# Output projection of a Mamba-style mixer: four native fp32 products, or three F32R products of rounded and low parts

## The chip, the cores and the metric

The kernel runs on the eight cores of one Trainium2 chip. Each core takes 8 of the 64 sequences, which is 512 tokens, and computes a whole decoder layer on them; the cores exchange nothing. The metric is the device time of the slowest core in microseconds (us). The engines of a core are TensorE (PE; its weight loads are PEld), VectorE (DVE), ScalarE (ACT), GpSimd (POOL) and SyncE (SP), which issues most of the DMAs.

## The reference

Three blocks follow each other, all in fp32: a Mamba-style mixer, a cross attention with rotary positions, and a feed-forward block with quantized weights. The mixer alone matters here:

```
proj = rms(x) @ in_proj_w.T                   # 256 -> z, xc (3072 each), B, C (128 each), dt (48)
xc = silu(conv4(xc))                          # causal, 4 taps, per channel
h = exp(A*dt)*h + B x;  y = h.C + D*xc        # 48 heads of 64 channels, state 128, 64 steps
y = rms(y) * silu(z)
out = y @ out_proj_w.T                        # 3072 -> 256
return x + out
```

## The kernel before

The order of every engine's work is written out by hand: each engine has one list of instructions and does them in that order, with waits on semaphores between the engines. Within the mixer the 48 heads are taken as 24 pairs of 128 channels (`PAIRS`), and pair k is on five engines at once, in different stages. The 512 tokens are on the free axis, or four tiles of 128 tokens (`TILES`).

On TensorE (lines 572 to 590) an iteration k of the pair loop does, in this order: `gate_in(k)`, the projection of z for this pair (six F32R products of 512 columns into the one bank `b_z`); `scan(k)`, the products with the decay matrices; `initial(k)`, the part of the initial state; `to_tokens(k+1)`, transposes; `conv_in(k+3)`, the projection of xc for a later pair (six F32R products); and `out_proj(k-1)`, which adds the pair before to the output in two banks that gather over all pairs. After pairs 1, 5, 9, 13 and 17 (`batch_after`) four products `difference` for later pairs stand around `out_proj`, two ahead of it and two behind it.

"Three products" is how the kernel does most of its projections: both operands are split into a rounded F32R part (`hi`) and what the rounding left (`lo`), and `three` (line 400) multiplies hi by hi, hi by lo and lo by hi. `out_proj` (line 492) is an exception: it multiplies the fp32 tile `yz` by the fp32 weights `wo_raw` as they are.

ScalarE (lines 890 to 925) does in iteration k: `round_zh(k+1)`, the rounding of a later pair's z weights; `square(k-1)`; `silu_z(k)`, the Silu of z in its bank, which waits for `gate_in(k)`; `round_wx(k+5)`, the rounding of xc weights five pairs ahead; `tokens(k+1)`; `conv(k+3)`. In the iterations named by `W_AT` and `WD_AT` it also rounds weights of the feed-forward block. After pairs 1, 5, 9, 13 and 17 it loads the table with the exponential, makes four `decay` tiles (two at the end of this iteration, two at the start of the next) and loads the Silu table again.

VectorE (lines 1106 to 1146) does `rest_zh(k+1)` (the low part of the z weights), then `ce`, `y` and `yz`, the last of which gates y with Silu(z) and announces it as `gate`; then, in some iterations, the low parts of feed-forward weights; then `taps(k+3)`, the four convolution taps; and in pairs 2 to 5 the rotation of the keys.

GpSimd (lines 1400 to 1416) does:

```
for k in range(PAIRS):
    if k + W_AHEAD < PAIRS:
        rest_wx(k + W_AHEAD)          # W_AHEAD = 5; waits for round_wx(k+5)
    if k + 2 < PAIRS:
        decay_matrix(k + 2)           # additions gd (every fourth time also dd), then e_sb
    if k >= 1:
        sum_squares(k - 1)
```

SP issues the loads in an order of its own (lines 359 to 384). The weights of `out_proj` are loaded into a ring of four buffers (`O_RAW`), each reloaded when its `out_proj` is done (`p_out`); behind each such wait the loads of the next z and xc weights are queued. `yz` has two buffers.

## Time and profile before

| | |
|---|---|
| median of 3 runs | 305.94 us (305.88 to 306.19) |
| the profiled execution | 305.43 us |
| its span on the slowest core (core 7) | 303.6 us |
| spans of the eight cores | 296.3 to 303.6 us |
| TensorE busy | 266.3 us (88%) |
| VectorE busy | 216.4 us (71%) |
| GpSimd busy | 166.4 us (55%) |
| ScalarE busy | 159.3 us (52%) |

The span runs from a core's first instruction to its last; some 1.8 us of the execution lie around it. Times of a row are counted from the start of the span. A busy TensorE is not one at its peak, since the ends of matmuls are modelled and consecutive ones overlap; the distance from start to start is the safer reading. A native fp32 product appears as two matmul records, an F32R product as one. The pair loop lies between about 33 and 209 us of the span.

### The profile page before, as it was taken

Reading aid. Unit: us, or ns where it says so; the run is one execution under the profiler, and the core shown is the slowest. Engines: PE = TensorE matmul, PEld = TensorE weight load, DVE = VectorE, ACT = ScalarE, POOL = GpSimd, SP = SyncE. Lnnn points to the kernel's source line nnn. Section 1 sums busy time; section 2 is a strip of 40 time slices with the busy share of each in tenths; the row PEclk is TensorE's granted clock in tenths of the full one; section 3 lists DMA queues with packets and bytes.
Section 4 is the critical chain, followed back from the end, with each engine's and each line's share of the span. In section 5 each row is a group of like instructions: output and inputs, shape, how many; then the busy total and the mean of one; then the engine's idle time right before and its main releaser. Section 6 shows DMA issues by size and latency. Waiting matters only on the chain.

```text
span 303.6 us, 6107 instructions; the slowest of 8 cores (296.3 to 303.6 us)
## 1 busy us (share of the span) xinstructions
PE 266.3 (88%) x2282; PEld 212.8 (70%) x2282; DVE 216.4 (71%) x381; ACT 159.3 (52%) x288; POOL 166.4 (55%) x157
## 2 busy tenths in 40 slices
PE   0898689979899999999989999799689989899991
PEld 0776556856688768868767788588576766899981
DVE  0689375999889959996998899553875466455463
ACT  2466648634874696478447845223344452724430
POOL 0598924877579839974966599354498000000000
PEclk9999669999999999999999999799979867799997
DMA  5932875555538354341515140000000000000011
GB/s 149 205 97 52 148 153 173 170 124 165 145 71 212 110 158 98 95 137 60 153 56 154 27 138 19 1 3 0 2 0 2 2 0 2 0 2 1 2 36 35
DMA packets 21831, 23.97 MB, mean 79 GB/s; under 512 B 6850, under 2 KB 18886, under 8 KB 21802
## 3 DMA queue, kind: packets, MB, share of 16 engines
q1 hardware_dynamic: 20522, 22.29, 28.4%
q10 hardware_dynamic: 1280, 1.30, 1.7%
q8 instruction: 18, 0.29, 0.4%
q14 instruction: 11, 0.09, 0.1%
HBM read 22.75 MB, written 0.82 MB: 78 GB/s over the span
## 4 chain that ended last, share of the span: by engine, by line
PE 54%; DVE 23%; issue 8%; ACT 6%; DMA 6%; SPq 2%; POOL 1%; POOLq 0%; DVEq 0%; ACTq 0%
PE psum L397 25%; PE psum L499 7%; DVE acc L1077 4%; PE psum L476 4%; PE psum L694 3%; PE psum L705 3%; PE psum L718 2%; DMA ident<-k_ident 2%; PE psum L451 2%; DMA eb<-ec_rows 2%; DVE yz L1127 2%; PE psum L681 2%; DVE y L1119 2%; DVE ce L1113 2%; ACT L922 2%
## 5 line engine op out<-in xcount | busy, mean ns | idle before, releaser
L1077 DVE SCALAR_TENSOR_TENSOR acc<-psum,par,acc 128x504 f32<-128x504 f32 (+2 forms) x72 | 52.7, 732 | 4.2 <-ACT acc L803 2.3
L499 PE MATMUL psum<-wo_raw,yz 128*128 128x256 f32 x192 | 45.3, 379 | 0.0
L397 PE MATMUL psum<-xh,zh 128*128 128x512 f32 x96 | 38.4, 441 | 5.5 <-DVE yz L1127 5.5
L1315 POOL TENSOR_TENSOR wx<-wx_raw,wx 128x256 fp32r<-128x256 f32 x24 | 17.8, 747 | 41.2 <-ACT wx L783 41.1
L499 PEld LDWEIGHTS psum<-wo_raw,yz 128*128 128x128 f32 x192 | 36.2, 189 | 5.6
L1311 POOL TENSOR_TENSOR rl<-rl,mhalf 128x1 f32<-128x1 f32 (+2 forms) x7 | 4.7, 676 | 63.9 <-DVE rl L1175 63.9
L1398 POOL TENSOR_TENSOR ssq<-ssq,sq 128x512 f32<-128x512 f32 x23 | 34.3, 1492 | 9.2 <-ACT sq L878 9.2
L397 PE MATMUL psum<-xh,wx 128*128 128x512 f32 x96 | 36.8, 425 | 1.2 <-DVE acc L1081 1.2
L1331 POOL TENSOR_TENSOR gd<-g_sb,dd 128x512 f32<-128x512 f32 x24 | 34.2, 1427 | 0.5
L1339 POOL TENSOR_TENSOR e_sb<-e_sb,gd 128x512 f32<-128x512 f32 x24 | 32.1, 1336 | 2.7 <-ACT e_sb L795 0.9
L882 ACT ACTIVATE psum<-psum 128x512 f32<-128x512 f32 x24 | 14.0, 582 | 29.1 <-PE psum L397 29.1
L803 ACT ACTIVATE acc<-psum,par 128x512 f32<-128x512 f32 x24 | 18.7, 779 | 19.2 <-PE psum L397 19.1
L1113 DVE TENSOR_TENSOR ce<-psum,eb 128x512 f32<-128x512 f32 x24 | 16.4, 685 | 15.9 <-PE psum L397 10.9
L397 PEld LDWEIGHTS psum<-xh,zh 128*128 128x128 f32 x96 | 19.0, 198 | 11.2 <-issue 7.5
L1085 DVE TENSOR_TENSOR zh<-zr_raw,zh 128x384 fp32r<-128x384 f32 x24 | 18.8, 785 | 10.5 <-ACT zh L789 10.5
L872 ACT ACTIVATE xt<-psum 128x512 f32<-128x512 f32 x24 | 14.3, 594 | 16.9 <-PE psum L451 16.8
L476 PEld LDWEIGHTS psum<-e_sb,xt 64*64 64x64 f32 x768 | 14.5, 145 | 12.0 <-issue 8.8
L397 PEld LDWEIGHTS psum<-xh,wx 128*128 128x128 f32 x96 | 18.6, 194 | 5.2 <-issue 1.4
L397 PE MATMUL psum<-ch,zh 128*128 128x512 f32 x48 | 21.4, 445 | 0.0
L1202 DVE TENSOR_REDUCE mx<-psum 128x8 f32<-128x512 f32 x16 | 10.6, 685 | 14.3 <-PE psum L694 14.1
L476 PE MATMUL psum<-e_sb,xt 64*64 64x64 f32 x768 | 18.0, 236 | 2.9 <-ACT xt L872 2.9
L397 PE MATMUL psum<-xl,zh 128*128 128x512 f32 x48 | 19.7, 410 | 0.0
(183 smaller groups left out, 630.6 us busy)
## 6 DMA issues: line engine op xcount, KB each, us to landing
eb<-ec_rows SPq DMA_DIRECT2D x24, 256.0 KB, 4.2
zr_raw<-zr SPq DMA_DIRECT2D x24, 192.0 KB, 3.4
wx_raw<-wx SPq DMA_DIRECT2D x24, 128.0 KB, 3.6
wo_raw<-wo SPq DMA_DIRECT2D x24, 128.0 KB, 2.2
raw_d<-f_wd SPq DMA_DIRECT2D x3, 256.0 KB, 3.3
raw<-f_wg SPq DMA_DIRECT2D x2, 352.0 KB, 3.2
raw<-f_wu SPq DMA_DIRECT2D x2, 352.0 KB, 5.1
out<-xo SPq DMA_DIRECT2D x4, 128.0 KB, 1.8
```

Of the source, the lines that this page charges most:

```text
L397: last = pe.matmul(into, lhs, rhs, start=i == 0, stop=i == len(parts) - 1)
L476: last = pe.matmul(y_banks[h * HP:(h + 1) * HP, b, t * S:(t + 1) * S], xt[r, k % 2, t, h * HP:(h + 1) * HP], e_sb[r, k % E_RING, h, t], st ...
L499: last = pe.matmul(b_o[t // 2][:, t % 2 * D:(t % 2 + 1) * D], yz[:, k % 2, t * P:(t + 1) * P], wo_raw[:, k % O_RAW], start=k == 0 and t % ...
L803: act.activation(acc[:, k % PRE], x_bank(k), ACT.Identity, scale=par[:, k, C_W + TAPS - 1:C_W + TAPS], bias=par[:, k, C_CB:C_CB + 1]).then ...
L872: act.activation(xt[:, k % 2], b_xt.rearrange("p (t c) -> p t c", c=P), ACT.Silu).then_inc(s["xt"], 1)
L1077: dve.scalar_tensor_tensor(a3[:, :, j:S], x3[:, :, 0:S - j], par[:, k, TAPS - 1 - j:TAPS - j], a3[:, :, j:S], ALU.mult, ALU.add).then_inc( ...
L1085: dve.tensor_tensor(zh[:, k % 2, 1], zr_raw[:, k % Z_RAW], zh[:, k % 2, 0].bitcast(F32), ALU.subtract).then_inc(s["zh_lo"], 1)
L1113: dve.tensor_tensor(ce[:], b_init, eb[:, k // 2 % 2, k % 2], ALU.mult).then_inc(s["ce"], 1)
L1315: pool.tensor_tensor(wx[:, k % X_SPLIT, 1], wx_raw[:, k % X_RAW], wx[:, k % X_SPLIT, 0].bitcast(F32), ALU.subtract).then_inc(s["wx_lo"], 1)
L1331: pool.tensor_tensor(gd[:, k % 2], spread(g_sb[:], 1, 2), spread(dd[:, k % BATCH], 2, TILES), ALU.add).then_inc(s["gd"], 1)
L1339: pool.tensor_tensor(e_sb[:, k % E_RING], e_sb[:, k % E_RING], gd[:, k % 2], ALU.mult).then_inc(s["m"], 1)
L1398: pool.tensor_tensor(ssq[:], ssq[:], sq[:, k % 2], ALU.add).then_inc(s["ssq"], 1)
```

## The change

`out_proj` gets its operands as split pairs. The work of splitting is spread over three engines:

- ScalarE: `round_out(k-1)` in iteration k, between `round_zh(k+1)` and `square(k-1)`. It rounds the output weights of the pair into `woh` (a copy of 128 x 256), once the load has landed and the `out_proj` before is done, and then the gated tile `yz` into `yzh` (128 x 512).
- GpSimd: `rest_wo(k-1)` in iteration k, between `decay_matrix(k+2)` and `sum_squares(k-1)`: the subtraction that gives the low part `wol` (128 x 256).
- VectorE: `rest_yz(k)` in iteration k, behind `taps(k+3)`: the subtraction that gives `yzl` (128 x 512).
- TensorE: `out_proj(k)` waits for `yz_lo` and `wo_lo` in place of `gate` and the load, and does twelve F32R products (four token tiles, three each).
- Buffers: `woh` and `wol` have one each; `yzh` and `yzl` two; `yz` one in place of two; the ring of raw weights has two buffers in place of four, and SP reloads one when `wo_lo` says that it has been split. Two loads of output weights ahead of the pair loop fall away.
- Several semaphores are merged to make room for the four new ones (`a_exp` with `a_neg`, `p_b` and `p_c` to `p_bc`, `xln` and `fln` into `ln`), with the counts adjusted.

```
-X_RAW, X_SPLIT, Z_RAW, O_RAW = 4, 3, 3, 4
+X_RAW, X_SPLIT, Z_RAW, O_RAW = 4, 3, 3, 2
...
+        wol = sb("wol", [P, WO], F32R)
+        woh = sb("woh", [P, WO], F32R)
...
-        yz = sb("yz", [P, 2, T])
+        yz = sb("yz", [P, T])
+        yzl = sb("yzl", [P, 2, T], F32R)
+        yzh = sb("yzh", [P, 2, T], F32R)
...
             def load_wo(k):
                 if k >= O_RAW:
-                    sp.wait_ge(s["p_out"], k - O_RAW + 1)
+                    sp.wait_ge(s["wo_lo"], k - O_RAW + 1)
...
             def out_proj(k):
 
-                pe.wait_ge(s["gate"], k + 1)
-                pe.wait_ge(s[f"wo_in{k % O_RAW}"], 16 * (k // O_RAW + 1))
+                pe.wait_ge(s["yz_lo"], k + 1)
+                pe.wait_ge(s["wo_lo"], k + 1)
                 if k == 0:
                     pe.wait_ge(s["k_raw"], 2)
                 for t in range(TILES):
-                    last = pe.matmul(b_o[t // 2][:, t % 2 * D:(t % 2 + 1) * D], yz[:, k % 2, t * P:(t + 1) * P],
-                                     wo_raw[:, k % O_RAW], start=k == 0 and t % 2 == 0, stop=k == PAIRS - 1,
-                                     skip_group_check=True)
+                    ts = slice(t * P, (t + 1) * P)
+                    for i, (lhs, rhs) in enumerate(three(yzh[:, k % 2, ts], yzl[:, k % 2, ts], woh[:], wol[:])):
+                        last = pe.matmul(b_o[t // 2][:, t % 2 * D:(t % 2 + 1) * D], lhs, rhs,
+                                         start=k == 0 and t % 2 == 0 and i == 0, stop=k == PAIRS - 1 and i == 2,
+                                         skip_group_check=True)
                 last.then_inc(s["p_out"], 1)
...
+            def round_out(k):
+
+                act.wait_ge(s[f"wo_in{k % O_RAW}"], 16 * (k // O_RAW + 1))
+                if k >= 1:
+                    act.wait_ge(s["p_out"], k)
+                act.activation(woh[:], wo_raw[:, k % O_RAW], ACT.Copy).then_inc(s["wo_hi"], 1)
+                act.wait_ge(s["gate"], k + 1)
+                act.activation(yzh[:, k % 2], yz[:], ACT.Copy).then_inc(s["yz_hi"], 1)
...
                 if k >= 1:
+                    round_out(k - 1)
                     square(k - 1)
                 if k:
                     silu_z(k)
...
+            def rest_yz(k):
+                dve.wait_ge(s["yz_hi"], k + 1)
+                dve.tensor_tensor(yzl[:, k % 2], yz[:], yzh[:, k % 2].bitcast(F32), ALU.subtract
+                                  ).then_inc(s["yz_lo"], 1)
...
+                rest_yz(k)
                 if KEY_AT <= k < KEY_AT + TILES:
                     key_rope(k - KEY_AT)
...
+            def rest_wo(k):
+                pool.wait_ge(s["wo_hi"], k + 1)
+                if k >= 1:
+                    pool.wait_ge(s["p_out"], k)
+                pool.tensor_tensor(wol[:], wo_raw[:, k % O_RAW], woh[:].bitcast(F32),
+                                   ALU.subtract).then_inc(s["wo_lo"], 1)
...
                 if k + 2 < PAIRS:
                     decay_matrix(k + 2)
                 if k >= 1:
+                    rest_wo(k - 1)
                     sum_squares(k - 1)
```

## Rows read from the trace of the kernel before

**Rows 1.** The page's first line, and its chain that ended last, by engine.
```profile
span 303.6 us, 6107 instructions; the slowest of 8 cores (296.3 to 303.6 us)
...
PE 54%; DVE 23%; issue 8%; ACT 6%; DMA 6%; SPq 2%; POOL 1%; POOLq 0%; DVEq 0%; ACTq 0%
```

**Rows 2.** Timeline, pairs 12 and 13: start, duration (us), engine, line, tiles, idle before.
```profile
121.50 0.58 PE L397 MATMUL psum<-xh,zh 128*128 128x512 f32 x1
...
126.41 1.89 PE L499 MATMUL psum<-wo_raw,yz 128*128 128x256 f32 x8
...
127.95 0.58 PE L397 MATMUL psum<-xh,zh 128*128 128x512 f32 x1
...
129.72 0.58 ACT L882 ACTIVATE psum<-psum 128x512 f32<-128x512 f32 x1 [1.40 <-PE psum L397]
...
130.21 0.41 ACT L783 ACTIVATE wx<-wx_raw 128x256 fp32r<-128x256 f32 x1
...
130.70 0.74 POOL L1315 TENSOR_TENSOR wx<-wx_raw,wx 128x256 fp32r<-128x256 f32 x1 [1.04 <-ACT wx L783]
```

**Rows 3.** The chain in order of time, pair 9's `out_proj`: start, us, what.
```profile
98.52 1.73 PE psum L499 x8
```

**Rows 4.** Timeline of GpSimd, pairs 8 and 10.
```profile
91.79 0.72 POOL L1315 TENSOR_TENSOR wx<-wx_raw,wx 128x256 fp32r<-128x256 f32 x1
...
95.09 1.28 POOL L1398 TENSOR_TENSOR ssq<-ssq,sq 128x512 f32<-128x512 f32 x1
...
113.55 1.04 POOL L1326 TENSOR_TENSOR dd<-d_all,eye 128x512 f32<-128x512 f32 x1
```

**Rows 5.** Timeline of TensorE, feed-forward: first of twelve F32R products, then the next group.
```profile
274.63 0.28 PE L397 MATMUL psum<-x2h,wh 128*128 128x256 f32 x1
...
276.17 0.39 PE L681 MATMUL psum<-wd_h,hid_h 128*128 128x256 f32 x1
```

**Rows 6.** Timeline of ScalarE behind pair 9.
```profile
107.32 2.27 ACT L795 ACTIVATE e_sb<-psum 128x512 f32<-128x512 f32 x4
109.61 1.28 ACT L894 ACT_TABLE_LOAD   x1
110.91 0.53 ACT L789 ACTIVATE zh<-zr_raw 128x384 fp32r<-128x384 f32 x1
111.34 0.62 ACT L878 ACTIVATE sq<-y 128x512 f32<-128x512 f32 x1
111.86 0.58 ACT L882 ACTIVATE psum<-psum 128x512 f32<-128x512 f32 x1
```

**Rows 7.** Lines 1085 and 1096 (VectorE): duration in ns, min/median/max, first and last start.
```profile
L1085 DVE TENSOR_TENSOR zh<-zr_raw,zh x24: 544/552/2302, 25.7 to 193.2; 128x384 fp32r<-128x384 f32 x24
...
L1096 DVE TENSOR_TENSOR wd_l<-raw_d,wd_h x3: 680/684/1630, 165.2 to 200.2; 128x512 fp32r<-128x512 f32 x3
```

**Rows 8.** Timeline of TensorE: starts of `gate_in` in pairs 1, 4, 19 and 22.
```profile
39.78 0.77 PE L397 MATMUL psum<-xh,zh 128*128 128x512 f32 x1 [1.07 <-DVE yz L1127]
...
64.79 0.47 PE L397 MATMUL psum<-xh,zh 128*128 128x512 f32 x1 [1.70 <-DVE yz L1127]
...
172.44 0.58 PE L397 MATMUL psum<-xh,zh 128*128 128x512 f32 x1
...
193.41 0.47 PE L397 MATMUL psum<-xh,zh 128*128 128x512 f32 x1 [2.04 <-DVE yz L1127]
```

**Rows 9.** Stretches: length, PE busy (records), granted clock, DMA share, GB/s.
```profile
193.40:197.86 4.46, 4.45 (x41) 0.62 0.01 2
200.41:203.38 2.97, 2.97 (x42) 1.00 0.02 6
...
64.80:68.00 3.20, 3.20 (x44) 1.00 1.02 241
```

More of the change, by code:

```diff
@@ L101, in program @@
         names = (
-            "norm_in par_in x_in id_in aux_in mask_in ctx_in tab_in wx_in0 wx_in1 wx_in2 wx_in3 zr_in0 zr_in1 zr_in2 "
+            "yz_hi yz_lo wo_hi wo_lo norm_in par_in x_in id_in aux_in mask_in ctx_in tab_in wx_in0 wx_in1 wx_in2 wx_in3 zr_in0 zr_in1 zr_in2 "
             "wo_in0 wo_in1 wo_in2 wo_in3 rows_out ec_out sta_in sta_in2 mov_in0 mov_in1 eb_in0 eb_in1 xw_in fw_in "
-            "y_out fill squared mean_sq pow xs x_tr x_hi x_lo aux_hi aux_lo a_exp a_neg p_dt p_b p_c bc_sb c_split "
+            "y_out fill squared mean_sq pow xs x_tr x_hi x_lo aux_hi aux_lo a_neg p_dt p_bc bc_sb c_split "
             "p_g g_sb v soft dt cum cum_hl ecs edge dd mask trig_d trig_a ctx_tr ctx_sb ctx_dup p_k krope_t krope_u "
@@ L107, in program @@
             "ce y sq ssq gate p_init p_xt xt p_sum two_x r1 ln ln_var x1 x1_tr x1_sb p_q rope_t rope_u rope q_tr "
-            "q_sb xb v2 kbd p_s mx sub ex p_pt pt p_av rec at p_at at_sb p_xo xr xln xvar raw_in wqc p_mean trig_q "
+            "q_sb xb v2 kbd p_s mx sub ex p_pt pt p_av rec at p_at at_sb p_xo xr xvar raw_in wqc p_mean trig_q "
             "reset_in pos_in xpow x2 x2_tr x2_hi x2_lo w_hi w_lo wd wd_hi wd_lo p_gu sg hid hid_hi hid_lo p_dn fr "
-            "fln fvar fpow xo").split()
+            "fvar fpow xo").split()
         s = {n: ctx.enter_context(nc.semaphore(n)) for n in names}
@@ L354, in _ @@
             load_eb(1)
-            load_wo(2)
             load_mov(1)
-            load_wo(3)
             for k in range(PAIRS):
@@ L523, in _ @@
             pe.wait_ge(s["aux_lo"], 2)
-            for b, lo, done in ((bank[3], 0, "p_b"), (bank[4], N, "p_c")):
+            for b, lo, done in ((bank[3], 0, "p_bc"), (bank[4], N, "p_bc")):
                 parts = []
@@ L827, in _ @@
                 act.activation(xh[:, kt], bank[kt], ACT.Copy, scale=norm_c[:, kt:kt + 1]).then_inc(s["x_hi"], 1)
-            act.activation(a_neg[:], dtp[:, 1:2], ACT.Exp).then_inc(s["a_exp"], 1)
+            act.activation(a_neg[:], dtp[:, 1:2], ACT.Exp).then_inc(s["a_neg"], 1)
             round_wx(1)
@@ L837, in _ @@
             act.activation(dt[:], dt[:], ACT.Ln, bias=1.0).then_inc(s["soft"], 1)
-            act.wait_ge(s["p_b"], 1)
+            act.wait_ge(s["p_bc"], 1)
             act.activation(b_sb[:], bank[3], ACT.Copy).then_inc(s["bc_sb"], 1)
-            act.wait_ge(s["p_c"], 1)
+            act.wait_ge(s["p_bc"], 2)
             act.activation(c_sb[:], bank[4], ACT.Copy).then_inc(s["bc_sb"], 1)
@@ L924, in _ @@
                         decay(i)
+            round_out(PAIRS - 1)
             square(PAIRS - 1)
@@ L1028, in _ @@
                                          ).then_inc(s["x_lo"], 1)
-            dve.wait_ge(s["a_exp"], 1)
+            dve.wait_ge(s["a_neg"], 1)
             dve.tensor_scalar(a_neg[:], a_neg[:], -1.0, None, ALU.mult).then_inc(s["a_neg"], 1)
@@ L1039, in _ @@
             dve.wait_ge(s["dt"], 1)
-            dve.wait_ge(s["a_neg"], 1)
+            dve.wait_ge(s["a_neg"], 2)
             dve.tensor_scalar(dt[:], dt[:], a_neg[:], None, ALU.mult).then_inc(s["dt"], 1)
@@ L1126, in _ @@
                     dve.wait_ge(s["p_out"], k - 1)
-                dve.scalar_tensor_tensor(yz[:, k % 2], y[:, k % 2], par[:, k, C_IW:C_IW + 1], b_z, ALU.mult,
+                dve.scalar_tensor_tensor(yz[:], y[:, k % 2], par[:, k, C_IW:C_IW + 1], b_z, ALU.mult,
                                          ALU.mult).then_inc(s["gate"], 1)
@@ L1229, in add_input @@
                 dve.wait_ge(s["xr"], n + 1)
-                variance(xr[:].unsqueeze(1), st6[:, n:n + 1], mv[:, n:n + 1], rl[:, n:n + 1], 1, "xln", X_LN * n, "xvar")
+                variance(xr[:].unsqueeze(1), st6[:, n:n + 1], mv[:, n:n + 1], rl[:, n:n + 1], 1, "ln", 2 * TILES + X_LN * n, "xvar")
             def norm(n):
@@ L1274, in final_statistics @@
                 dve.wait_ge(s["fr"], half + 1)
-                variance(r1[:, h], st6[:, h], mv[:, h], rl[:, h], 2, "fln", 4 * half, "fvar")
+                variance(r1[:, h], st6[:, h], mv[:, h], rl[:, h], 2, "ln", 4 * TILES + 4 * half, "fvar")
             def final_norm(half):
@@ L1415, in _ @@
                     keys(0)
+            rest_wo(PAIRS - 1)
             sum_squares(PAIRS - 1)
```

## The prediction, made before the change was timed

> **What bounds the kernel now.** I read the page first for its chain of waits, then a timeline of one iteration of the 24-pair loop, then the timelines of GpSimd and ScalarE alone, then stretches by granted clock. The profiled execution has a span of 303.6 us, and over it the chain is 54% TensorE and 23% VectorE [rows 1]. Call S the moment when the first matmul of `gate_in(k)` starts. From S(12) = 121.50 to S(13) = 127.95 is 6.45 us, and in between TensorE goes from one group of matmuls to the next [rows 2]: the iteration is TensorE's. `out_proj` starts at S + 4.91 (126.41) and is on the chain with 1.73 us for its eight records [rows 2, 3].
>
> The other engines trail. In iteration 13 ScalarE starts its Silu of z at S + 1.77 (129.72), when `gate_in` is through, then `round_wx` 0.49 later (130.21), and GpSimd starts `rest_wx` 0.49 after that (130.70) [rows 2]. GpSimd then runs `rest_wx`, the addition `gd` and the multiplication `e_sb` back to back; from the start of `rest_wx` to the start of what follows `e_sb` is 95.09 - 91.79 = 3.30 us [rows 4]. So GpSimd reaches the end of `e_sb` at S + 1.77 + 0.49 + 0.49 + 3.30 = S + 6.05, which is 1.14 us after `out_proj` has begun. That harms nothing now, as what it makes there is for two pairs ahead and the sum of squares behind it is wanted only at the very end.
>
> **TensorE's part.** Four fp32 products, recorded as eight matmuls in 1.73 us, become twelve F32R ones of 256 columns. The feed-forward stage runs this very shape at full clock: twelve start at 274.63 and the next group starts at 276.17, 1.54 us [rows 5]. I take 1.50 with the restart after a wait. The gain is 0.23 us an iteration, 0.31 at best (1.42 where nothing waits), so 24 x 0.31 = 7.4 us is the ceiling.
>
> **The new wait, which decides.** `out_proj(k-1)` now also waits for `wo_lo`, from `rest_wo(k-1)` on GpSimd. There it is queued behind `rest_wx(k+5)` and `decay_matrix(k+2)` of the same iteration. `rest_wx(k+5)` waits for `round_wx(k+5)` on ScalarE, which is queued behind `silu_z(k)`, which waits for `gate_in(k)`, which stands on TensorE behind `out_proj(k-2)`. So this is a ring of one iteration, with no run-ahead:
>
> S to Silu 1.77; to `round_wx` 0.49; to `rest_wx` 0.49; to the end of `e_sb` 3.30 [rows 2, 4]; `rest_wo` 0.74, as `rest_wx` has the same operation and shape [rows 4]; pickup by TensorE 0.07; `out_proj` and restart 1.50. Sum **8.36 us** against 6.45. TensorE stands idle from the end of `conv_in` (S + 4.91) to S + 6.86, 1.95 us.
>
> Three things could lengthen this ring further, and I cost them at nothing. `woh` and `yzh` are put ahead of the Silu on ScalarE, but start when `out_proj(k-2)` is done, about S + 0.2. `woh` takes 0.41 (`round_wx` has its shape); `yzh` and the square take 0.52 each from start to start (111.34 to 111.86) [rows 2, 6]. Queued they end near S + 1.6, before the Silu can start. Should that cover fail, each 0.1 us shows in every iteration. `rest_yz(k-1)` on VectorE waits for `yzh`, is 0.68 us long where a like operation had the engine [rows 7], and is done by about S + 2.5, while the ring needs it at S + 6.86. SP's queue now stops at `load_wo` until `rest_wo` is done, with the loads of z and x weights behind it; those are wanted one to two iterations later, over 8 us, and land in 2 to 4.
>
> **The iterations with a table load.** After pairs 1, 5, 9, 13 and 17 ScalarE loads the exponential table, makes four `decay` tiles and loads the Silu table again. Two of the four need banks whose `difference` matmuls come behind `out_proj` on TensorE. Times from S of the batch iteration: `out_proj` ends at 8.36; the third `difference` is in PSUM at 8.8; two `decay` at 0.57 each bring 10.0 (four in 2.27); the table 1.28, 11.3; `round_zh` 0.43, `woh` 0.31, `yzh` and the square 0.52 each, so Silu starts at 13.1 [rows 6]. Then 0.49 + 0.49, and GpSimd's chain 3.30 with the extra `dd` of 1.04 and its gap, 1.10 (113.55, just behind `rest_wx`) [rows 4], `rest_wo` 0.74, 0.07 and 1.50. The two iterations take **20.8 us**.
>
> VectorE has operations with two SBUF inputs that keep GpSimd waiting or wait for it. The same `zh` took 0.54 to 2.30 us [rows 7]. In the ring's GpSimd stretch there are the six conversions of the feed-forward weights (pairs 8, 10, 12, 14, 15, 17), which I charge 0.7 us each, about the length of `rest_yz` alone: 4.2 us. The bounds are 0 and 6 x 1.63, the longest such operation, 9.8 [rows 7].
>
> **The sum.** From S(1) = 39.78 to S(19) = 172.44 is 132.66 us now [rows 8]. After: five batch pairs of 20.8 = 104.0, eight plain iterations of 8.36 = 66.9, and 4.2; 175.1. That is **+42.4 us**. From pair 19 on there is no `rest_wx` left, so the ring opens: TensorE gains up to 0.31 in four iterations and in the last product, VectorE, which sets the end there, pays `rest_yz` of 0.68 to 1.63 three times; between -1.5 and +4.9, I take +1.2.
>
> **The clock.** After TensorE sat idle 2.04 us it ran 193.41 to 197.86 at a granted 0.62, partly at the lower of its two levels (1.2 GHz, not 2.4), and needed 4.46 us for a gate, scan and initial that took 2.97 at 1.00 [rows 8, 9]. After an idle time of 1.70 us it stayed at 1.00 [rows 8, 9]. The eight plain iterations now idle 1.95, nearest to the 2.04 that lost 1.5 us, but phase matters; half of them gives 8 x 0.75 = 6 us (bounds 0 and 12). The five iterations after a batch idle over 5 us, and `out_proj` and `gate_in` behind it lie in the ring: 2.0 each, between 1.5 and their whole length again (1.42 + 1.39 = 2.8): 10 us (bounds 7.5 and 14). Together **+16**.
>
> The Trainium skill ("TensorE: Matmul & The Clock Gate", HAM oscillation) says that a long idle gap between groups of matmuls throttles the clock afresh each time. By a strict reading only the long gaps would be charged, and the sum would be 6 us less; the 2.04 us gap of this trace speaks against that reading.
>
> 305.43 us (the profiled execution) + 42.4 + 1.2 + 16 = 365.0. The runs' median is 305.94, 0.5 above; I forecast **365.5 us**.
>
> **Rivals.** *The clock holds.* The ring as above but no clock loss: 305.9 + 43.6 = 349.5. For it speaks the 1.70 row, against it the 2.04 row.
>
> *The clock falls in every gap.* 8 x 1.5 + 5 x 2.8 = 26, and up to 1.5 more in each batch iteration, 7.5: 375.5 to 383.
>
> *VectorE and the shared access set the pace.* If GpSimd were early enough after all, `rest_yz` at 0.68 and its collisions with GpSimd would remain: 24 x 0.68 - 24 x 0.31 = +9, at 1.63 +32; I take 315. The Trainium skill ("GPSIMD Engine Reference", Specifications) lists VectorE instructions with two SBUF inputs as contending with GpSimd, and `rest_yz` is one; the spread of `zh` agrees. Against it: in the ring GpSimd is idle from S to S + 2.75, when `rest_yz` runs.
>
> *Faster.* TensorE stays the bound and gains 0.31 in some 18 iterations that ScalarE's tables don't hold up: -5.6, 300.3 us. The mechanism is that `rest_wo` comes in time, and the point is S + 4.91: GpSimd's chain would have to be 1.95 us shorter than its rows, or `rest_wx` not be held by the Silu. The rows of iteration 13 show it held.
>
> **How the numbers follow.** Ring with part of the clock lost 0.52 (355 to 376); clock holds 0.17; clock falls everywhere 0.13; VectorE sets the pace 0.10; faster 0.05; gain and stalls cancel 0.03. The range takes in the first three, less what lies beyond 384: 347 to 384 us. A change under 0.2% is not told from none by this measurement. Slower 0.52 + 0.17 + 0.13 + 0.10 = 0.92, same 0.03, faster 0.05.
>
> **What would show it.** Right: TensorE idle about 2 us ahead of each `out_proj` with GpSimd's `wol` as releaser, 5 us after a batch; plain iterations of 8.4 us, batch pairs near 21; twelve matmuls in about 1.5 us; GpSimd idle ahead of `wx`, released by ScalarE; a ring gone from pair 19; granted clock below 1.00 behind the gaps. Wrong: `out_proj` released by VectorE's `yzl`, iterations near 6.2 us, or `wol` ready before `conv_in` ends.

## The result, and the profile after

The changed kernel takes 369.55 us (median of 4 runs, 369.35 to 369.58) against 306.06 us for the kernel before beside it (4 runs, 305.88 to 306.25): a ratio of 1.207, 95% interval 1.205 to 1.209. The forecast was 365.5 us in a range of 347 to 384.

The first lines of the page of the changed kernel answer to [rows 1]: the span, the busy time of each engine, the clock that TensorE was granted in 40 slices of the span, and the chain that ended last, by engine.

```profile
span 367.7 us, 6441 instructions; the slowest of 8 cores (362.7 to 367.7 us)
...
PE 284.7 (77%) x2378; PEld 231.6 (63%) x2378; DVE 223.9 (61%) x405; ACT 180.0 (49%) x336; POOL 180.9 (49%) x181
...
PEclk9998888888968897698968889799998766859998
...
issue 34%; POOL 26%; PE 25%; DVE 9%; ACT 2%; DMA 2%; POOLq 0%; SPq 0%; DVEq 0%; ACTq 0%
```

GpSimd had 1% of the chain and has 26%; TensorE falls from 54% to 25%. The largest share, the 34% of issue, is no work: read in order of time the chain stays on GpSimd from 32 to 231 us, and its issue there is mostly GpSimd's idle time ahead of `wx`, such as the 4.24 us ahead of 129.51 below. No engine is busier than 77%, which is how a ring of waits looks: each engine in it waits for the next. The table of waits names its links (engine, tile and line that waited, the instruction that ended the wait; us in total, times, longest):

```profile
POOL wx L1336 <- ACT wx L787: 86.4, 19, 7.6
...
ACT woh L889 <- PE psum L503: 64.0, 18, 7.5
...
DVE yzl L1123 <- ACT yzh L891: 56.5, 21, 5.8
PE psum L503 <- POOL wol L1417: 50.7, 17, 6.2
```

TensorE's `out_proj` (line 503) waits for GpSimd's `wol`, GpSimd's `wx` for ScalarE, and these are among the largest waits of the pair loop. One plain iteration in the timeline, answering to [rows 2] (start, duration, engine, line, tiles, and in brackets the idle time before and what ended it):

```profile
119.36 0.74 POOL L1336 TENSOR_TENSOR wx<-wx_raw,wx 128x256 fp32r<-128x256 f32 x1 [4.25 <-ACT wx L787]
120.06 1.29 POOL L1352 TENSOR_TENSOR gd<-g_sb,dd 128x512 f32<-128x512 f32 x1
121.43 1.28 POOL L1360 TENSOR_TENSOR e_sb<-e_sb,gd 128x512 f32<-128x512 f32 x1
122.66 1.38 POOL L1417 TENSOR_TENSOR wol<-wo_raw,woh 128x256 fp32r<-128x256 f32 x1
...
124.18 0.36 PE L503 MATMUL psum<-woh,yzh 128*128 128x256 f32 x1 [2.26 <-POOL wol L1417]
...
125.73 0.63 PE L399 MATMUL psum<-xh,zh 128*128 128x512 f32 x1
...
128.53 0.58 ACT L895 ACTIVATE psum<-psum 128x512 f32<-128x512 f32 x1 [1.05 <-PE psum L399]
129.03 0.41 ACT L787 ACTIVATE wx<-wx_raw 128x256 fp32r<-128x256 f32 x1
129.51 0.74 POOL L1336 TENSOR_TENSOR wx<-wx_raw,wx 128x256 fp32r<-128x256 f32 x1 [4.24 <-ACT wx L787]
```

From one `wx` to the next is 129.51 - 119.36 = 10.15 us, link by link: GpSimd's three operations to the start of `wol` 3.30, `wol` and pickup 1.52, `out_proj` 1.55, S to Silu 2.80, `round_wx` 0.50, `wx` 0.48. `wol` took 1.38 and not 0.74 here, and S to Silu 2.80 and not 1.77. The first ran beside VectorE's conversion `wl` (from 122.25, 1.20 us), one of the six that the prediction charged 0.7 us each. The second has its reason in the clock. Stretches of the same trace (length; busy us and records of PE, PEld, DVE, ACT, POOL; granted clock; DMA share; GB/s), answering to [rows 9]; the first runs from S(1) to S(19), as [rows 8] did for the kernel before:

```profile
38.82:234.26 195.44, 142.43 (x1155) 113.24 (x1154) 117.63 (x188) 101.48 (x182) 107.66 (x101) 0.84 0.29 85
103.47:106.16 2.69, 2.69 (x12) 2.69 (x13) 0.00 (x0) 0.00 (x0) 1.78 (x2) 0.50 0.34 80
122.00:124.10 2.10, 0.00 (x0) 0.00 (x0) 2.10 (x3) 1.15 (x2) 2.10 (x3) 1.00 0.00 0
125.73:129.30 3.57, 3.57 (x40) 2.49 (x38) 1.28 (x3) 2.23 (x5) 0.00 (x0) 0.54 0.56 170
135.69:139.20 3.51, 3.51 (x47) 2.75 (x46) 0.00 (x0) 3.48 (x6) 0.00 (x0) 1.00 0.41 147
157.43:162.43 5.00, 5.00 (x58) 4.22 (x59) 3.28 (x7) 2.28 (x5) 1.99 (x3) 1.00 0.44 120
```

TensorE idles from 122.00 to 124.10; the twelve products behind the idle time still run fast, but the `gate_in` and scan behind them run at 0.54, nearly all of the time at 1.2 GHz. Behind a batch, idle 5.87 us, the twelve products themselves run at 0.50 and take 2.69 us. The shorter gaps did not do this: the last two stretches lie behind gaps of 1.15 us (a batch iteration) and 1.51 us (a plain one), at 1.00.

From S(1) to S(19) the loop takes 195.44 us (core 6, the slowest) in place of 132.66 (core 7), **+62.8** of the 64.1 us by which the span grew; by the median of the eight cores it is 192.63 in place of 131.15, +61.5. The eight plain iterations take 9.42 to 10.15 us (mean 9.70), the five pairs of a batch and the iteration behind it 22.78 to 25.05 (mean 23.57). At pair 19 the ring opens: `out_proj` at 231.56 still waited 5.48 us for `wol` (as the one behind pair 5 had, at 103.47), the next one at 239.25 for nothing, and S(19) to S(20) is 240.68 - 234.26 = 6.42 us.

```profile
103.47 0.55 PE L503 MATMUL psum<-woh,yzh 128*128 128x256 f32 x1 [5.87 <-POOL wol L1417]
...
157.43 0.36 PE L503 MATMUL psum<-woh,yzh 128*128 128x256 f32 x1 [1.51 <-POOL wol L1417]
...
231.56 0.55 PE L503 MATMUL psum<-woh,yzh 128*128 128x256 f32 x1 [5.48 <-POOL wol L1417]
...
240.68 0.40 PE L399 MATMUL psum<-xh,zh 128*128 128x512 f32 x1
```

Behind the loop, from S(19) to VectorE's first `wqc`, in the attention, is 36.54 us (270.80 - 234.26), where the kernel before has 37.19 (209.63 - 172.44). But its core 7 is the longest of the eight there; the others take 33.97 to 35.77. By the median of the eight cores this stretch is 34.00 before and 37.31 after: 3.3 more. From there to the end it is 2.93 us more on these two cores (96.90 against 93.97), in code of the attention and the feed-forward part that only had semaphores merged. The eight cores of the kernel before lie between 93.40 and 98.48 us there, at granted clocks of 0.82 to 0.89, and the medians are 94.43 before and 94.84 after; so the 2.93 is no more than cores of one execution differ by.

Of the experiments below, the group with `e2_wx_early`, `e3_one_product`, `e5_splits_unused` and `e6_no_yzl` ran on a chip on which the kernel before itself took 304.8 to 321.5 us, because one or both dies were often held at a lower clock; so no ratio is given for these four, and they are read by stretches of cores that were not.

### The profile page after: what moved, and what is told of

It reads as the page before. It is cut to its first block, busy times and chain, and to the rows that moved or that the text cites. A ratio compares the mean times of both kernels' runs of the same rounds, so it can differ in the third digit from the quotient of the medians.

```text
span 367.7 us, 6441 instructions; the slowest of 8 cores (362.7 to 367.7 us)
## 1 busy us (share of the span) xinstructions
PE 284.7 (77%) x2378; PEld 231.6 (63%) x2378; DVE 223.9 (61%) x405; ACT 180.0 (49%) x336; POOL 180.9 (49%) x181
## 4 chain that ended last, share of the span: by engine, by line
issue 34%; POOL 26%; PE 25%; DVE 9%; ACT 2%; DMA 2%; POOLq 0%; SPq 0%; DVEq 0%; ACTq 0%
POOL gd L1352 7%; PE psum L399 7%; POOL ssq L1426 6%; POOL wx L1336 4%; POOL wol L1417 4%; PE psum L698 3%; PE psum L709 2%; PE psum L722 2%; PE psum L408 2%; DMA ident<-k_ident 2%; PE psum L503 2%; PE psum L685 2%; POOL e_sb L1360 2%; PE psum L738 2%; POOL dd L1347 1%
## 5 line engine op out<-in xcount | busy, mean ns | idle before, releaser
L503 PE MATMUL psum<-woh,yzh 128*128 128x256 f32 x96 | 33.8, 352 | 53.1 <-POOL wol L1417 50.7
L1336 POOL TENSOR_TENSOR wx<-wx_raw,wx 128x256 fp32r<-128x256 f32 x24 | 18.9, 793 | 86.5 <-ACT wx L787 86.4
L503 PEld LDWEIGHTS psum<-woh,yzh 128*128 128x128 f32 x96 | 22.8, 237 | 61.0 <-issue 59.8
L1123 DVE TENSOR_TENSOR yzl<-yz,yzh 128x512 fp32r<-128x512 f32 x24 | 17.0, 707 | 56.6 <-ACT yzh L891 56.5
L889 ACT ACTIVATE woh<-wo_raw 128x256 fp32r<-128x256 f32 x24 | 9.9, 413 | 64.0 <-PE psum L503 64.0
L503 PE MATMUL psum<-woh,yzl 128*128 128x256 f32 x96 | 32.4, 337 | 0.0
L503 PE MATMUL psum<-wol,yzh 128*128 128x256 f32 x96 | 31.9, 332 | 0.0
L399 PEld LDWEIGHTS psum<-xh,zh 128*128 128x128 f32 x96 | 23.8, 248 | 7.8 <-issue 3.0
L807 ACT ACTIVATE acc<-psum,par 128x512 f32<-128x512 f32 x24 | 18.6, 775 | 15.6 <-PE psum L399 15.6
L503 PEld LDWEIGHTS psum<-woh,yzl 128*128 128x128 f32 x96 | 23.4, 243 | 0.0
L503 PEld LDWEIGHTS psum<-wol,yzh 128*128 128x128 f32 x96 | 23.2, 241 | 0.1
L1417 POOL TENSOR_TENSOR wol<-wo_raw,woh 128x256 fp32r<-128x256 f32 x24 | 19.2, 799 | 7.9 <-ACT woh L889 7.9
```

What stands on the lines that cost most here:

```text
L399: last = pe.matmul(into, lhs, rhs, start=i == 0, stop=i == len(parts) - 1)
L503: last = pe.matmul(b_o[t // 2][:, t % 2 * D:(t % 2 + 1) * D], lhs, rhs, start=k == 0 and t % 2 == 0 and i == 0, stop=k == PAIRS - 1 and i ...
L807: act.activation(acc[:, k % PRE], x_bank(k), ACT.Identity, scale=par[:, k, C_W + TAPS - 1:C_W + TAPS], bias=par[:, k, C_CB:C_CB + 1]).then ...
L1123: dve.tensor_tensor(yzl[:, k % 2], yz[:], yzh[:, k % 2].bitcast(F32), ALU.subtract).then_inc(s["yz_lo"], 1)
L1336: pool.tensor_tensor(wx[:, k % X_SPLIT, 1], wx_raw[:, k % X_RAW], wx[:, k % X_SPLIT, 0].bitcast(F32), ALU.subtract).then_inc(s["wx_lo"], 1)
L1417: pool.tensor_tensor(wol[:], wo_raw[:, k % O_RAW], woh[:].bitcast(F32), ALU.subtract).then_inc(s["wo_lo"], 1)
```

## The experiments

### Is it the ring? `wol` made first on GpSimd

```
@@ GpSimd, iteration k
+                if k >= 1:
+                    rest_wo(k - 1)
                 if k + W_AHEAD < PAIRS:
                     rest_wx(k + W_AHEAD)
                 if k + 2 < PAIRS:
                     decay_matrix(k + 2)
                 if k >= 1:
-                    rest_wo(k - 1)
                     sum_squares(k - 1)
```

> One edit: on GpSimd rest_wo(k-1) goes to the front of iteration k, ahead of rest_wx(k+5) and decay_matrix(k+2); all work stays. Ring theory (out_proj waits for wol, which is queued on GpSimd behind rest_wx, which waits for the Silu that waits for gate_in behind the out_proj before): the ring opens, wol is there about S + 1.5, TensorE and VectorE set the pace again, plain iterations 6.2 to 6.6 us, 300 to 314 us in all. Port theory (the added subtractions of VectorE and GpSimd collide in SBUF, and that is the loss): the same subtractions are done, so most of the loss stays, 340 us or more.

Measured: 327.67 us (326.61 to 328.9), ratio to the kernel before 1.066 (1.057 to 1.074). The same work in another order takes 42 us less. The queue position of one 0.74 us operation is two thirds of the loss. But 327.7 is above the 300 to 314 that the ring theory gave, and 21 us remain; what they are is taken up further below.

### What does the clock cost? Zero products in the gaps

Products of a zero tile with the identity, added to an output bank, stand ahead of `out_proj` in iterations 2 to 18, so that TensorE hardly idles while it waits; all else is as in the changed kernel.

```
+                if 2 <= k <= 18:
+                    for _ in range(24 if len(batch_after(k - 1)) else 6 if len(batch_after(k)) else 8):
+                        pe.matmul(b_o[0][:, 0:P], zeros[:], ident[:], start=False, stop=False, skip_group_check=True)
```

> One edit: ahead of out_proj in pairs 2 to 18 TensorE does fp32 products of a tile of zeros, which add zero to an output bank: 8 in a plain iteration, 24 behind a batch, 6 in a batch iteration, sized to end before wol comes. Nothing else changes. Ring theory with the clock falling in the gaps: the waits stay, but gate_in and out_proj run at full clock; the sum without clock loss was 349.5 us, so 344 to 353 us, plain iterations 8.4 us. If the clock is not what the sum lacked (the excess is slower hand-over between engines): 367 to 372 us.

Measured: 351.59 us (351.11 to 355.83), ratio 1.146 (1.133 to 1.159), 18 us less than the changed kernel though it does 208 products more (416 matmul records). The stretch from S(1) to S(19), with the granted clock in the third place from the end:

```profile
39.66:216.40 176.74, 167.56 (x1571) 145.03 (x1571) 117.82 (x188) 99.77 (x181) 106.56 (x100) 0.99 0.33 94
```

With the clock at 0.99 the loop takes 176.74 us, **18.7** less than the 195.44 at 0.84. This separates the two terms of the prediction: the ring alone is 176.74 - 132.66 = **+44.1**, the clock +18.7. These are the slowest cores of three runs; the medians of the eight cores (131.15, 176.88 and 192.63) give +45.7 for the ring and +15.8 for the clock. The filling did not lengthen the ring: `out_proj` starts 0.14 or 0.15 us behind the end of `wol`, as in the changed kernel, but for the first filled iteration (0.24). Its plain iterations take 8.30 to 8.94 us (mean 8.57), its batch pairs 20.84 to 23.03 (mean 21.63). One `out_proj` of it:

```profile
117.20 0.36 PE L504 MATMUL psum<-woh,yzh 128*128 128x256 f32 x1 [0.76 <-POOL wol L1422]
...
118.70 0.40 PE L400 MATMUL psum<-xh,zh 128*128 128x512 f32 x1
...
120.32 0.58 ACT L899 ACTIVATE psum<-psum 128x512 f32<-128x512 f32 x1
```

The twelve products take 1.50 us in this plain iteration (118.70 - 117.20), and 1.51 behind the batch after pair 5, where they took 2.69; S to Silu is 1.62, where the plain iteration of the changed kernel shown above took 2.80.

### Is the link GpSimd's queue? Its subtraction twice

```
                 pool.tensor_tensor(wol[:], wo_raw[:, k % O_RAW], woh[:].bitcast(F32), ALU.subtract).then_inc(s["wo_lo"], 1)
+                pool.wait_ge(s["wo_lo"], 2 * k + 1)
+                pool.tensor_tensor(wol[:], wo_raw[:, k % O_RAW], woh[:].bitcast(F32), ALU.subtract).then_inc(s["wo_lo"], 1)
```

The waits for `wo_lo` count two for each pair.

> One edit: rest_wo does its subtraction twice, the second behind the first, and only then counts as done: 0.69 us and a hand-over of about 0.05 more on GpSimd per pair. Ring theory: GpSimd idles over 40% of the loop and yet each repeat shows in full in the ring's 18 iterations, +12 to +14 us, 381 to 384 us. If GpSimd's wait is only a symptom (TensorE or VectorE sets the pace): 369 to 373 us.

Measured: 393.27 us (392.13 to 394.42), ratio 1.280. That is 23.7 us more than the changed kernel, well above what was expected. In the stretch from S(1) to S(19):

```profile
40.45:256.08 215.63, 150.37 (x1155) 120.26 (x1155) 119.47 (x188) 100.39 (x179) 119.45 (x119) 0.80 0.27 78
```

it is 215.63 - 195.44 = 20.2 us more in 18 iterations, 1.12 each (21.4 by the medians of the cores). One subtraction with its step to the next is 0.80 us (142.45 to 143.25 in this trace), so 14.4 us are the operation, one for one in the ring; the granted clock fell from 0.84 to 0.80 beside it, and the remaining 5.8 us are put down to that without a run of their own. The expectation left the clock out.

### Is it VectorE instead? Its subtraction twice

```
+                dve.tensor_tensor(yzl[:, k % 2], yz[:], yzh[:, k % 2].bitcast(F32), ALU.subtract).then_inc(s["yz_lo"], 1)
+                dve.wait_ge(s["yz_lo"], 2 * k + 1)
                 dve.tensor_tensor(yzl[:, k % 2], yz[:], yzh[:, k % 2].bitcast(F32), ALU.subtract).then_inc(s["yz_lo"], 1)
```

> One edit: rest_yz does its subtraction twice, 0.62 us and a hand-over more on VectorE per pair, with two SBUF inputs as the first. Ring theory: it runs while GpSimd is idle and the ring needs it over 4 us later, so nothing in pairs 1 to 18 and at most 0.7 in each of the last five: 369.5 to 373 us. Port theory: 24 more collisions of 0.6 us or more, +15 us, 384 us or more.

Measured: 380.37 us (379.21 to 380.44), ratio 1.236, 10.8 us more, above the 0 to 3.5 expected. A quarter to a half of it lies in the ring: from S(1) to S(19) it is 198.00 us, 2.6 more than on core 6 of the changed kernel, although VectorE is busy 21.0 us longer there. By the median of the eight cores it is 198.45 against 192.63, 5.8 more.

```profile
39.17:237.17 198.00, 142.57 (x1155) 113.39 (x1155) 138.66 (x206) 101.00 (x182) 110.34 (x101) 0.84 0.31 85
```

From S(19) to `wqc`, where the ring is open and the doubled subtraction lies on the path, it is 41.74 in place of 37.31 us (medians), 4.4 more. So the ring hides more than half of 18 further subtractions of 0.7 us (12.6 us), and not all of them: the expectation had put nothing in the ring, and at most 3.5 us behind it. What carries the 2.6 to 5.8 us, no run shows.

### Is TensorE's own time in the ring? One product

```
-                    for i, (lhs, rhs) in enumerate(three(yzh[:, k % 2, ts], yzl[:, k % 2, ts], woh[:], wol[:])):
+                    for i, (lhs, rhs) in enumerate([(yzh[:, k % 2, ts], woh[:])]):
```

> out_proj does only the product of the two rounded parts, four matmuls instead of twelve; the two products with a low part are left out, while all splits, waits and buffers stay. Ring theory: out_proj lies in the ring of 18 iterations with 1.55 us and would take about 0.55, so some 18 x 0.95 = 17 us go, less what the longer idle time of TensorE costs in clock: 349 to 360 us. Rival (the ring closes on GpSimd and ScalarE alone and TensorE's products are beside it): 366 to 370 us, no change. If the added matmul time were the whole loss, it would come back to about 306.

Measured: 344.34 to 350.5 us, median 346.43, lower than either theory. On core 1 the stretch from S(1) to S(19) is

```profile
38.99:209.64 170.65, 123.46 (x1010) 90.25 (x1011) 116.89 (x188) 101.21 (x182) 105.57 (x99) 0.86 0.33 96
```

24.8 us less than core 6 of the kernel with twelve products, and 21.9 less than its core 1 (192.54): 1.22 to 1.38 an iteration and not 0.95. The reason is visible from `out_proj` to the next `gate_in`: the four products take 0.55 us in every plain iteration and 0.55 to 0.99 behind a batch; the twelve took 1.50 to 2.70 and 2.70. Behind its gaps the twelve ran in part at a granted 0.50 (103.47:106.16), so each one left out there is worth more.

### Where to cut the ring: `round_wx` ahead of the Silu

```
@@ ScalarE, iteration k
+                if k + W_AHEAD < PAIRS:
+                    round_wx(k + W_AHEAD)
                 if k >= 1:
                     round_out(k - 1)
                     square(k - 1)
                 if k:
                     silu_z(k)
-                if k + W_AHEAD < PAIRS:
-                    round_wx(k + W_AHEAD)
```

> ScalarE's rounding of the next x weights, round_wx(k+5), is moved ahead of round_out, the square and the Silu of its iteration; rest_wo stays where it is, behind rest_wx and decay_matrix on GpSimd. Ring theory with the Silu as its link: GpSimd no longer waits for the Silu, rest_wx starts near S + 0.5 instead of S + 2.8, e_sb ends near S + 3.8 and wol near S + 4.5, just ahead of the end of conv_in at S + 4.9; so the plain iterations fall from 9.7 to 6.5 to 7.5 us, the ones behind a batch keep a few us of stall, and the whole is 318 to 342 us. Rival, GpSimd's own load (its 5.4 us of work an iteration, lengthened by VectorE's operations, whatever starts it): plain iterations above 9 us and over 355 us.

Measured: 342.01 to 343.99 us, median 343.37, just above the range of its theory and far below the rival's 355. From S(1) to S(19) it is 169.07 us on core 5, 26.4 less than core 6 of the changed kernel and 23.4 less than its core 5; plain iterations take 6.79 to 8.75:

```profile
40.26:209.33 169.07, 133.57 (x1154) 105.40 (x1155) 145.69 (x188) 100.32 (x180) 116.34 (x101) 0.91 0.37 99
```

So the wait of `rest_wx` for the Silu is a link of the ring. Cutting it here is worth less than moving `rest_wo`, which leaves nothing of GpSimd's 3.3 us ahead of `wol`.

### What the splits cost when nothing waits for them

`out_proj` is the native fp32 product again and waits for gate and load alone; all splits are still made.

```
-                pe.wait_ge(s["yz_lo"], k + 1)
-                pe.wait_ge(s["wo_lo"], k + 1)
+                pe.wait_ge(s["gate"], k + 1)
+                pe.wait_ge(s[f"wo_in{k % O_RAW}"], 16 * (k // O_RAW + 1))
...
+                    last = pe.matmul(b_o[t // 2][:, t % 2 * D:(t % 2 + 1) * D], yz[:, k % 2, ts],
+                                     wo_raw[:, k % O_RAW], start=k == 0 and t % 2 == 0, stop=k == PAIRS - 1,
+                                     skip_group_check=True)
```

> out_proj is the native fp32 one again, from yz and wo_raw, and waits only for the gate and the load; all four splits are still made, in their places, and nothing on TensorE waits for them (woh and yz have two buffers for it). What is left of the loss is the elementwise work by itself: VectorE's 0.7 us and its collisions, ScalarE's 0.95, GpSimd's 0.74. Ring theory: the wait is the loss, and the time comes back to 308 to 328 us, near or below the kernel that makes the wol first (327.7), since the native products cost 0.2 us more an iteration. Rival (the load on VectorE, ScalarE and GpSimd is the loss, whoever waits): above 345 us.

Measured: 328.45 to 339.62 us, median 333.64. The lowest lies just above the ring theory's 308 to 328 and the highest below the rival's 345: nearer the ring theory, and in neither range. The lowest is about what the kernel with `wol` first takes. On core 3, from S(1) to S(19):

```profile
39.41:193.64 154.23, 132.78 (x1083) 100.79 (x1083) 133.77 (x185) 101.81 (x183) 108.55 (x96) 0.95 0.38 106
```

That is 21.6 us over the 132.66 of the kernel before (19.4 by the medians of the cores), and TensorE was never idle ahead of `out_proj` in it. So the loss has two parts: the wait of TensorE for the split operands, and beneath it some 20 us that the elementwise work costs even when TensorE waits for none of it.

### The other 21 us: leaving out one subtraction or the other

All from the kernel that makes `wol` first. Without VectorE's subtraction:

```
-                pe.wait_ge(s["yz_lo"], k + 1)
+                pe.wait_ge(s["yz_hi"], k + 1)
...
+                    for i, (lhs, rhs) in enumerate([(yzh[:, k % 2, ts], woh[:])] + 2 * [(yzh[:, k % 2, ts], wol[:])]):
...
-                rest_yz(k)
```

> The kernel that makes wol first on GpSimd (327.7 us), without VectorE's subtraction rest_yz: the third product repeats the second, yzh by wol, so that TensorE's work is the same, and out_proj waits for the rounding yzh instead. The low part of yz is left out. If the 22 us that the kernel with wol first still lies above the kernel before come from VectorE's subtraction (its 0.7 to 1.8 us and what it does to the zh behind it in its collisions with GpSimd): 298 to 308 us, at or under the kernel before. If they come from ScalarE's two roundings or from GpSimd's fuller queue: 318 to 328 us.

The third product repeats the second here, and VectorE's next `yz` waits for the rounding `yzh`. Measured: 309.44 to 316.59 us, median 310.97, on which nothing is rested. Once more on another chip:

> The kernel that makes wol first, without VectorE's subtraction (the low part of yz is left out and the third product repeats the second), once more on another chip, beside the next three. Theory, VectorE's subtraction is the whole rest of the loss: 303 to 308 us, within 1% of the kernel before, with plain iterations of 6.2 to 7.9 us. Rival, ScalarE's roundings and GpSimd's fuller queue cost too: 312 us or more.

Measured: 306.30 us (305.23 to 309.02, 10 runs), ratio 1.002 (0.998 to 1.005): the whole rest of the loss is gone. Without GpSimd's subtraction instead, VectorE's kept:

```
-                pe.wait_ge(s["wo_lo"], k + 1)
+                pe.wait_ge(s["wo_hi"], k + 1)
...
-                    rest_wo(k - 1)
```

> The kernel that makes wol first, without GpSimd's subtraction rest_wo instead (the low part of wo is left out and the second product repeats the first; out_proj waits for woh). VectorE's subtraction stays and still meets GpSimd's rest_wx, gd, e_sb and the sum of squares. Theory, VectorE's subtraction and its collisions with whatever runs on GpSimd: most of the loss stays, 316 to 326 us. Rival, GpSimd's fuller queue is the rest of the loss: 303 to 310 us.

Measured: 321.98 us (320.59 to 323.62), ratio 1.054 (1.047 to 1.062): the loss is 5.4% in place of 6.6, so most of it stays, as VectorE's theory had it. And with another operation in the place of VectorE's:

```
-                dve.tensor_tensor(yzl[:, k % 2], yz[:], yzh[:, k % 2].bitcast(F32), ALU.subtract
-                                  ).then_inc(s["yz_lo"], 1)
+                dve.tensor_scalar(yzl[:, k % 2], yzh[:, k % 2].bitcast(F32), 0.0, None, ALU.mult
+                                  ).then_inc(s["yz_lo"], 1)
```

> The kernel that makes wol first, with VectorE's subtraction of two inputs in SBUF put in its place by an operation of the same tile and size with one input, yzh times zero (the low part of yz is left out; all twelve products stay). Theory, the collision: an operation with one SBUF input does not wait for GpSimd, takes 0.3 to 0.7 us every time, zh behind it falls back towards 0.7 us, and the time is 303 to 312 us. Rival, VectorE is simply full, or any operation there meets GpSimd: 318 to 328 us.

Measured: 324.79 us (324.1 to 329.4), ratio 1.063 (1.057 to 1.069). The theory of the collision fell, by 13 us; the rival's range holds the time. Two things were wrong in it. First, an operation with one input in SBUF can also be held up by GpSimd: of its 24 executions twelve took 0.41 to 0.43 us and six 0.55 or 0.56, but six took 0.99 to 1.57. All six began within 0.02 us of the start of a GpSimd operation: three beside one of 0.73 or 0.74 us took 0.99 to 1.01, three beside a `gd` of 1.27 to 1.29 took 1.56 or 1.57. Five others began as close to the start of one and took 0.41; there the GpSimd operation was the longer one (four `ssq` of 1.56 to 1.58, where others took some 1.28). One of the six in the timeline:

```profile
106.96 1.29 POOL L1352 TENSOR_TENSOR gd<-g_sb,dd 128x512 f32<-128x512 f32 x1
106.97 1.57 DVE L1123 TENSOR_SCALAR yzl<-yzh 128x512 fp32r<-128x512 f32 x1
108.33 1.33 POOL L1360 TENSOR_TENSOR e_sb<-e_sb,gd 128x512 f32<-128x512 f32 x1
108.46 1.62 DVE L1100 TENSOR_TENSOR zh<-zr_raw,zh 128x384 fp32r<-128x384 f32 x1
```

Second, VectorE has no room for it at any length. The stretches from S(1) to S(19), first of the kernel before:

```profile
39.78:172.44 132.66, 125.86 (x1083) 98.01 (x1083) 113.27 (x167) 85.44 (x146) 91.91 (x79) 0.99 0.46 126
```

with `wol` first:

```profile
39.19:190.69 151.50, 127.39 (x1154) 100.90 (x1155) 131.90 (x185) 102.39 (x183) 109.38 (x98) 0.95 0.41 111
```

the same with one input:

```profile
39.13:185.55 146.42, 126.01 (x1154) 99.15 (x1155) 126.19 (x185) 100.80 (x181) 105.94 (x97) 0.97 0.40 114
```

without GpSimd's subtraction, and without VectorE's:

```profile
40.16:185.63 145.47, 125.86 (x1155) 100.84 (x1155) 126.57 (x185) 101.87 (x183) 96.11 (x79) 0.95 0.43 115
```

```profile
40.86:175.70 134.84, 122.82 (x1154) 98.18 (x1155) 110.29 (x166) 99.42 (x181) 105.36 (x96) 0.97 0.46 124
```

Take VectorE's busy time (the third, DVE) from the length: 19.4 in the kernel before, then 19.6, 20.2 and 18.9, and 24.6 in the last. In the three kernels with an operation for `yzl`, VectorE is idle for the same 19 to 20 us whatever the operation is (16 to 20 over all their cores), and the length moves with its busy time one for one: 5.7 us less work, 5.1 less time; 5.3 less, 6.0 less. VectorE sets the pace there. TensorE's waits agree: its `gate_in` waits for VectorE's `yz`, which has to have read the bank (us in total, times, longest), in the kernel before, with `wol` first and without VectorE's subtraction:

```profile
PE psum L397 <- DVE yz L1127: 5.5, 4, 2.0
...
PE psum L399 <- DVE yz L1147: 15.6, 12, 2.9
...
PE psum L399 <- DVE yz L1149: 3.9, 3, 2.9
```

What no run tried is the subtraction at another place in VectorE's queue; it stands ahead of `zh`, `ce`, `y` and `yz` of the next pair.

In `wol` first VectorE is 18.6 us busier than before. The subtraction itself is a good part of this (18 at 0.7 us would be 12.6), the rest is stretching: of its 24 executions 18 took 0.68 to 0.82 us, six 1.27 to 2.43; and the `zh` behind it in the queue grew with it, to a mean of 1.09 us against 0.79 in the kernel before. Its groups on the page with `wol` first:

```profile
L1123 DVE TENSOR_TENSOR yzl<-yz,yzh 128x512 fp32r<-128x512 f32 x24 | 23.1, 962 | 15.5 <-ACT yzh L891 15.5
...
L1100 DVE TENSOR_TENSOR zh<-zr_raw,zh 128x384 fp32r<-128x384 f32 x24 | 26.2, 1090 | 0.0
```

In the changed kernel, slowed by the ring, the same two had room:

```profile
L1123 DVE TENSOR_TENSOR yzl<-yz,yzh 128x512 fp32r<-128x512 f32 x24 | 17.0, 707 | 56.6 <-ACT yzh L891 56.5
...
L1100 DVE TENSOR_TENSOR zh<-zr_raw,zh 128x384 fp32r<-128x384 f32 x24 | 17.0, 710 | 0.0
```

### Does less on TensorE help at all? Two products

```
+                    for i, (lhs, rhs) in enumerate([(yzh[:, k % 2, ts], woh[:]), (yzh[:, k % 2, ts], wol[:])]):
```

> As e6b_no_yzl, with the repeated third product left out too: eight matmuls instead of twelve for out_proj, and no low part of yz. If TensorE sets the pace of most iterations once nothing waits, 0.47 us in each of some 18 of them go, about 8.5 us: 294 to 299 us, which would be under the kernel before. Rival, what is freed on TensorE goes to waits on VectorE's gate and ScalarE's table loads: 301 to 306 us.

Measured: 309.18 us (308.35 to 310.15), ratio 1.012 (1.006 to 1.018). Not faster, and above the rival's range too. Iterations without a stall did gain: 5.67 us where twelve products take 6.14. But on the slowest cores S(1) to S(19) takes 137.44 us against 134.84, at a granted clock of 0.94 against 0.97, and the iterations with the batches of pairs 9 and 13 take 9.33 and 9.19 against 8.49; the medians of the eight cores are 134.30 and 133.87.

```profile
38.57:176.01 137.44, 120.25 (x1082) 92.56 (x1083) 111.94 (x166) 99.61 (x182) 105.32 (x97) 0.94 0.45 122
```

That the shorter groups left gaps which cost clock fits these numbers; no run here separates it from VectorE's pace. No version that was run beats the kernel before.

## Why the prediction was right, and where its sizes were off

**The mechanism** is the one forecast, link by link: the ring from `gate_in` over Silu, `round_wx`, `rest_wx`, `decay_matrix`, `rest_wo` and `out_proj`, shown by undoing it (moving `rest_wo`, 42 us back), by cutting another link (`round_wx` early, 23 to 26 us of the stretch), and by lengthening it (20 us in the same stretch). The signs of it appeared: `wol` as releaser of `out_proj` after 2.26 us of idle time and 5.87 behind a batch, `wx` released by ScalarE, a loop that opens at pair 19, a clock under 1.00 behind most gaps. The sizes listed with them (plain iterations of 8.4, batch pairs near 21, twelve matmuls in 1.5) were those of a ring at full clock; the changed kernel shows 9.70, 23.57 and 1.50 to 2.70, the filled one 8.57, 21.63 and 1.50.

**The ring's size.** Forecast +42.4, measured +44.1 with the clock held (+45.7 by the medians of the cores): plain iterations at 8.36, with 4.2 us of conversions spread over the loop, against 8.57 measured; batch pairs at 20.8 against 21.63. The plain iterations of pairs 7, 11 and 16 take 8.30 or 8.31, so the links add up (S to Silu was 0.15 shorter than taken, the pickup 0.07 longer); those of pairs 8 and 12, with a conversion, take 0.62 or 0.63 more, where 0.7 was charged. The edits costed at nothing were free: the Silu waited for `gate_in` and not for the two roundings (idle 1.05 us ahead of it, released by TensorE), and of the changed kernel's waits of `out_proj` 50.7 us went to `wol` against 0.5 to `yzl`.

**The clock's size** came out near the forecast, and not by the parts forecast: +16 stands against +18.7 on the slowest cores and +15.8 by the medians. From the start of `out_proj` to the next Silu is 3.12 us in the filled kernel (1.50 + 1.62); what core 6 of the changed kernel takes more is the price of a gap. The five gaps behind a batch cost 1.31 to 2.38 us, mean 1.89, where 2.0 each was charged. The plain ones were charged 1.5 us in half the cases, on the word of one gap of 1.70 us that kept the clock and one of 2.04 that lost it. On core 6 seven of the eight lose, 1.22 to 1.51 us each, 9.7 in all and not 6; the gap of 1.51 us keeps 1.00. On the eight cores together 52 of 64 lose. So "half of them" is the step that was wrong: nearly all lose, at nearly the rival's 1.5. The 9.7 lies within the bounds of 0 to 12, and that the sum still came out near is in part luck.

The Trainium skill ("TensorE: Matmul & The Clock Gate", HAM oscillation) names long idle gaps as what throttles TensorE between groups of matmuls. The trace agrees for the gaps of over 5 us: on core 6 all five were followed by twelve products at 0.50. By a strict reading the plain gaps of some 2 us would have cost nothing; seven of them cost 9.7 us.

**Behind the ring** the forecast was +1.2, and on the two slowest cores the trace shows -0.65 to the end of the loop. That rests on core 7 of the kernel before, the longest of its eight there; by the medians it is +3.3, within the bounds of -1.5 and +4.9 and 2.1 above what was taken. VectorE's subtraction costs there, as the prediction said: with `wol` first the same stretch is 40.29 with it and 35.12 without it (`e6b_no_yzl`). The +2.93 in the attention and feed-forward parts, which the prediction had not considered, is spread between cores (+0.4 by the medians).

Together the span grew by 64.1 us against 59.6 forecast (42.4 + 1.2 + 16). On the slowest cores the 4.5 us between are 1.7 of the ring, 2.7 of the clock, -1.85 behind the ring, 2.93 after it, and -0.96 ahead of S(1), so some of them cancel.

**The rivals.** "VectorE and the shared access set the pace" did not describe the changed kernel, where VectorE's subtraction doubled costs 2.6 us in the ring on the slowest core and 5.8 by the medians. But it describes what lies beneath: with the ring opened the time is 327.7, between its 315 and the +32 that it gave for stretched operations. "Faster" would have needed both gone; even then (without `rest_yz`) the kernel is at 306.3, no faster than before, although TensorE's group is shorter.

## What to carry to other kernels

When an operation on a fast engine gets a new producer, ask where in the producer's queue it stands and what the instructions ahead of it wait for: if the answer leads back to the operation's own engine, the queue order has made a ring, and its length, not any engine's load, is the time of an iteration. Then look at the next engine: moving the producer to the front gave 42 us back and uncovered a VectorE with no room for 0.7 us more an iteration. And ask of each gap that opens on TensorE what the clock does behind it: here most of them had to be paid a second time, with 1.2 to 2.4 us.

## What the hardware showed that was not expected

Of the 64 idle gaps ahead of a plain `out_proj` on the eight cores of the changed kernel, 52 were followed by a lower clock (a mean of 0.66 to 0.75 from `out_proj` through the next `gate_in` and scan), at a price of 1.22 to 1.51 us each on core 6, on top of the gap. All ten gaps of up to 1.80 us kept 1.00, as did the 32 of the batch iterations, of 1.07 to 1.80 us; of the 54 from 1.82 us on, two kept it (1.84 and 2.15). The two rows of the kernel before fit that: 1.70 kept it, 2.04 lost it. The length of the gap is not all, though: in `e3_one_product` (core 1) gaps of 1.87 and 1.92 us kept it too; what else counts, no run here isolates. And filling the gaps with idle work (208 products with zeros) made the kernel 18 us faster.

An elementwise operation on VectorE with a single input in SBUF took 0.42 us alone and 1.57 when GpSimd's 1.29 us `gd` had started 0.01 us before it, nearly the wait for `gd` and then its own time. Where the two started together it was VectorE's that was late six times, and GpSimd's that was longer five times. The Trainium skill ("SBUF — State Buffer", Who interferes with whom) has VectorE and GpSimd share a pair of ports that one of them holds for a whole instruction, and counts `tensor_scalar` among the operations that can ask for it; the trace agrees that one of the two is held up. It differs in one place: the six that began 0.47 or 0.48 us into a `wol` of 0.73 to 0.75 us took only 0.55 or 0.56, less than the rest of it and their own time would make. Whether the ports came free early or GpSimd's recorded end is late, no run here shows.
